# Expert-weight casts issued as half-size transfers in the second half of each step, with none in the last step

## The diff under test

Each cast of 128 rows becomes two transfers of 64 rows, 48 in all. They are events of their own now, where they hung on the query pieces of GpSimd before. Step 0 issues eight halves, each of steps 1 to 4 seven, steps 5 and 6 six each, all in the second half of these steps (from the first norm of the next chunk on), and step 7 none. The wait ahead of the second stage counts twice as many transfers.

```diff
+    casts = [("cast", i, 0) for i in range(6 * NE)]
     for c in range(NCH):
...
+        def cast(count):
+            ev.extend(casts[:count])
+            del casts[:count]
+
...
             a(("specB", 0), ("prod", 0), ("scan", 0), ("g", 0))
+            cast(2)
...
-            a(("specA", 2), ("scan", 1), ("g", 1), ("specB", 2), ("prod", 2), ("specA", 3), ("scan", 2),
-              ("g", 2), ("specB", 3))
+            a(("specA", 2), ("scan", 1), ("g", 1))
+            cast(2)
+            a(("specB", 2), ("prod", 2), ("specA", 3), ("scan", 2), ("g", 2), ("specB", 3))
+            cast(2)
             b(("tp1", 0), ("tp1", 1), ("tp1", 2), ("tp1", 3))
+            cast(2)
...
             b(("st1", 1), ("nm1", 0))
+            cast(1)
             scatter(per)
...
             b(("st1", 2), ("nm1", 1))
+            cast(1)
             scatter(per)
...
             b(("st1", 3), ("nm1", 2))
+            cast(1)
             scatter(per)
...
             b(("nm1", 3))
+            cast(1)
             scatter(per)
             f(("down", 0))
             b(("tp1", 0))
+            cast(1)
...
             b(("tp1", 1))
+            if c <= 4:
+                cast(1)
             scatter(per)
             f(("down", 2))
             b(("tp1", 2))
+            cast(1)
             scatter(per)
...
-            rows = slice((i // 3) * 128, (i // 3 + 1) * 128)
-            pool.dma_start(out=eb_d[i % 3][rows, :], in_=ew_dr[i % 3][rows, :]
-                           ).then_inc(eb_out[i % 3], 16)
+            rows, kind = slice(i // 6 * 128 + i % 2 * 64, i // 6 * 128 + i % 2 * 64 + 64), i // 2 % 3
+            pool.dma_start(out=eb_d[kind][rows, :], in_=ew_dr[kind][rows, :]
+                           ).then_inc(eb_out[kind], 16)
...
             elif kind == "g" and a < 3:
                 query(pool, tick, TMPP[:, :], c, a, pool_g)
-                cast_expert(c * 3 + a)
+            elif kind == "cast":
+                cast_expert(c)
...
-                    pool.wait_ge(eb_out[i], 16 * NE)
+                    pool.wait_ge(eb_out[i], 32 * NE)
```

More of the change, by code:

```diff
@@ L1175, in gpsimd_prog @@
             rstd(t, dve_var1, t + 1, pool_rs1)
-        cast = 0
         for kind, c, a in EVENTS:
```

## What the kernel has to compute

```python
x = x + attn(layernorm(x))            # x: (8, 4096, 1024) f32
x = x + ffn(layernorm(x))

def attn(x):
    q, k, v = x @ Wq.T, x @ Wk.T, x @ Wv.T
    mem = cumsum(fft(k) * fft(v), axis=-2)
    return ifft(mem * conj(fft(q))).real

def ffn(x):                           # E = 8 experts, 2 per token, F = D = 1024
    shared = (silu(x @ sw_gate) * (x @ sw_up)) @ sw_down
    w = renormalised top-2 of softmax(x @ gate_w)
    routed = sum over e of w[:, e] * ((silu(x @ ew_gate[e]) * (x @ ew_up[e])) @ ew_down[e])
    return shared + routed
```

## Baseline

| what | value |
|---|---|
| median of three runs | 1971.72 us (1946.54 to 1986.4) |
| the profiled execution's own time | 1962.66 us |
| span of the profiled core (1, the slowest) | 1961.1 us; the cores 1924.1 to 1961.1 |
| TensorE matmul | 1703.1 us busy, 87% |
| VectorE | 822.0 us, 42% |
| GpSimd | 624.7 us, 32% |
| ScalarE | 493.9 us, 25% |
| GpSimd's DMA queue (software_dynamic) | 265.48 MB, 66.4% of 16 engines |
| SyncE's DMA queue (hardware_dynamic) | 58.19 MB, 14.2% of 16 engines |

### One profiled run, no edit

The page is one execution under the profiler, slowest core; times in us unless marked ns, Lnnn a source line. Parts: engine busy times, 40 slices in busy tenths (PEclk is TensorE's granted clock), DMA queues, the critical chain, the costliest instruction groups (busy, mean ns, idle before and its releaser), DMA issues.

```text
span 1961.1 us, 26222 instructions; the slowest of 8 cores (1924.1 to 1961.1 us)
## 1 busy us (share of the span) xinstructions
PE 1703.1 (87%) x9238; PEld 849.4 (43%) x9238; DVE 822.0 (42%) x1315; ACT 493.9 (25%) x712; POOL 624.7 (32%) x636
## 2 busy tenths in 40 slices
PE   4879999989997099898549989998999998999897
PEld 1334444444443044343214454544464545454454
DVE  4458586777665158585222212221222221222222
ACT  2634243333332033232102112211121211221120
POOL 0154242423624015174031342242234223323321
PEclk9889999999998599999779999998999998999999
DMA  9998949484989858459985788978878878887885
GB/s 291 219 146 112 145 92 141 93 117 102 90 64 110 97 97 95 89 60 88 83 142 186 198 233 248 237 214 250 227 205 242 233 216 222 242 230 217 222 239 101
DMA packets 51232, 325.35 MB, mean 166 GB/s; under 512 B 11128, under 2 KB 11384, under 8 KB 38528
## 3 DMA queue, kind: packets, MB, share of 16 engines
q0 software_dynamic: 34048, 265.48, 66.4%
q1 hardware_dynamic: 17056, 58.19, 14.2%
HBM read 317.81 MB, written 117.77 MB: 222 GB/s over the span
## 4 chain that ended last, share of the span: by engine, by line
PE 62%; DVE 16%; another core or an unknown queue 12%; issue 4%; ACT 2%; DMA 1%; SPq 1%; POOL 1%; DVEq 0%; ACTq 0%; POOLq 0%
PE PB L466 23%; PE PA L466 21%; PE PCD L466 12%; PE PE L466 4%; DVE X L867 2%; DVE TMPV L777 2%; DVE PROD L776 1%; DMA XLNTA<-wv 1%; DVE STATS L817 1%; DVE MEM L851 1%; DVE X L869 1%; DVE STATS L818 1%; DVE X L870 1%; PE PE L473 1%
## 5 line engine op out<-in xcount | busy, mean ns | idle before, releaser
L466 PE MATMUL PCD<-XLNTA,M 128*128 128x512 bf16 x1024 | 239.3, 388 | 20.8 <-ACT XLNTA L665 12.3
L1149 POOL DMA_INDIRECT XLN<-xl,TAB x78 | 78.2, 1003 | 514.6 <-DMA TAB<-t,TI 342.7
L1048 DVE TENSOR_TENSOR HU<-SSB,PB 128x512 bf16<-128x512 bf16 (+1 forms) x128 | 78.4, 612 | 301.5 <-PE PB L466 215.5
L1048 DVE TENSOR_TENSOR HU<-SSB,PA 128x512 bf16<-128x512 bf16 (+1 forms) x128 | 78.3, 612 | 290.6 <-PE PA L466 141.4
L712 ACT ACTIVATE SSB<-PA 128x512 bf16<-128x512 f32 (+1 forms) x128 | 68.5, 535 | 512.8 <-PE PA L466 355.0
L466 PE MATMUL PA<-XLNTB,SH 128*128 128x512 bf16 x512 | 122.5, 393 | 74.0 <-ACT SSB L712 53.8
L1117 POOL TENSOR_TENSOR RSTD<-VE,METAC 128x1 f32<-128x1 f32 x64 | 37.3, 583 | 458.3 <-DVE VE L820 458.1
L466 PE MATMUL PB<-XLNTB,RING 128*128 128x512 bf16 (+1 forms) x768 | 157.5, 359 | 9.6 <-DVE YR L1107 6.7
L466 PEld LDWEIGHTS PCD<-XLNTA,M 128*128 128x128 bf16 x1024 | 101.1, 100 | 143.7 <-issue 32.9
L466 PE MATMUL PA<-XLNTB,RING 128*128 128x512 bf16 (+1 forms) x768 | 155.2, 355 | 3.7 <-issue 1.6
L466 PE MATMUL PA<-XT,RING 128*128 128x512 bf16 (+1 forms) x768 | 136.8, 332 | 19.4 <-ACT SSB L712 10.7
(11 more groups left out here) (222 smaller groups left out, 2358.3 us busy)
## 6 DMA issues: line engine op xcount, KB each, us to landing
X<-x SPq DMA_DIRECT2D x32, 512.0 KB, 16.5
ebg<-ewg POOLq DMA_DIRECT2D x8, 2048.0 KB
ebu<-ewu POOLq DMA_DIRECT2D x8, 2048.0 KB, 33.9
ebd<-ewd POOLq DMA_DIRECT2D x8, 2048.0 KB, 39.7
y<-X SPq DMA_DIRECT2D x32, 512.0 KB, 8.0
xl<-XLN SPq DMA_DIRECT2D x32, 256.0 KB, 3.5
X<-wq SPq DMA_DIRECT2D x4, 1024.0 KB, 15.6
SH<-wk SPq DMA_DIRECT2D x4, 1024.0 KB, 27.1
```

Source lines behind the costliest of these rows:

```text
L466: i = pe.matmul(out, l, r, start=(k == 0), stop=(k == len(parts) - 1))
L1048: v.tensor_tensor(HU[:, fm * TC:fm * TC + cols], SSB[:, 0:cols], PAIR[fm % 2][:, 512:512 + cols], OP.mult).then_inc(dve_hu, 1)
L1149: pool.indirect_dma_start(out=xslot(t), out_offset=None, in_=xl_d[:, :], in_offset=bass.IndirectOffsetOnAxis(ap=tab(s)[:, 2 * t:2 * t + 1] ...
```

## Measured

Faster: a run takes 0.93% less time than it did.

The changed kernel took 1944.45 us (median), the kernel before 1964.95 us in the same comparison: a ratio of 0.9907, 95% interval 0.9879 to 0.9936. It is faster by 0.9%, about 18 us, where 58 were forecast. The medians are of all executions, while the ratios leave out those in which the cores of one die (four of the eight) ran at a lowered clock, and of the one profile taken in such an execution, that of the run with casts put back into the last step, only cores 0 to 3, on the other die, are used.

What follows compares the result with a forecast made beforehand. The prediction took TensorE to bound the first stage wherever transfers arrive in time; gains of 24 us in step 7 and 34 in step 5 take 58 us off the profiled 1962.66, giving 1905 us, between 1865 and 1955.

Steps and rivals of the forecast that it cites:

- TensorE sets the pace unless transfers come late: First stage: matmuls set step length when transfers arrive in time, as in step 2, 94.60 us of matmuls in 99 us.
- The long step 5 is a transfer queue that does not drain, filled by casts and scatters together: Step 5, 159 us with 99.07 us of matmuls: undrained transfers delay row loads and normed-row stores; excess about 60 us.
- Of step 5's excess of 60 us, 34 are gained: Step 5: a first half free of new casts gains 34 us, though late step 4 casts run on and scatters stay.
- The other steps have almost nothing to give: First-stage steps other than 5 and 7: almost no gain; step 2's excess over its matmuls is 4 us.
- The strongest way to the other side: Late casts hit result stores every step; six steps stall about 15 us each, about 2029 us; chance 0.06 slower by over 2%.
- The last step gains 24 us without its casts: Step 7, 154 us with 121.64 us of matmuls: losing its three casts brings it near 130 us, a gain of 24.
- The sum: Whole kernel: 24 us from step 7 plus 34 from step 5, 58 us off the profiled 1962.66.

## Review

### Why the prediction failed: step 4 gave the gain of step 5 back

The main cause of the small gain: the second half of the steps was the better place for step 5, which became shorter by 34 us (160 to 126), but the seventh half-size cast of step 3, issued with six others right before the result stores, made step 4 longer by 29 us (101 to 130). With six such casts a step instead of seven, still in the second half, step 4 took 100 us and step 5 121; with the seventh put back in step 3 alone, step 4 took 119 us, on a chip on which the changed kernel took 120. The scatters of step 4 have their part in it: with all seven halves, but the scatters held back, step 4 took 100 us.

- *TensorE sets the pace unless transfers come late.* Right. Steps 2 and 3 took 206.9 us together against 206.5 before, although the row loads there now start 36 to 38 us behind the first result store, where they started 12 us behind it.
- *The long step 5 is a transfer queue that does not drain, filled by casts and scatters together.* Right. With the scatters held back until step 6, steps 4 and 5 of the changed kernel took 100 and 101 us instead of 130 and 126. With the casts taken out of both, step 5 took 102 us and step 4 111.
- *Of step 5's excess of 60 us, 34 are gained.* Right. That the size came out to the microsecond is luck: 34.3 us in one pair of profiles, 25.5 in a second pair from another chip. It is the place in the step that does it: with the same halves, as many in each step, issued in the first half of the step, step 5 took 159 us again.
- *The other steps have almost nothing to give.* This is the step that failed: it put the other steps at nothing. They had little to give, but step 4 had something to lose: 29.0 us in one pair of profiles, 19.0 in the other. The prediction let casts issued late in step 4 run into step 5, and did not ask what those issued late in step 3 do to step 4. There the chain on SyncE's queue is: result stores land in 37 us instead of 6, so the row loads that take their place start late; the last of them goes out 84 us behind the first store, and the stores of normed rows, in order behind the loads, later still; ScalarE's next norm waits for those stores, 37 us in step 4, where it had not waited before.
- *The strongest way to the other side: late casts delay the row loads by 36 us in every step, and six steps stall by 15 us.* The first half of it came true in kind: in steps 2, 3, 4 and 6 the row loads started 35 to 38 us behind the first result store (on the profiled core), where they had started 12 to 13 us behind it, so some 24 us later, not 36. The stall did not follow from it, since a step has slack. In steps 2 and 3, where no scatters ran beside them, the loads were all out 66 and 68 us behind the first store, in time; in step 4, with the first scatters, it was 84 us, and late. Nor does the last load decide alone: in step 6, with hardly a scatter, it went out at 82 us, yet the normed rows' stores behind it landed in 7 us, where they took 22 to 38 in step 4, and the step was no longer than before.
- *The last step gains 24 us without its casts.* Right in kind, mis-sized, and put in the wrong place. Step 7 itself did not become shorter (117.5 to 119.8 us, from the first result store of step 6 to that of step 7); the window of 154 us from which the 24 were taken ended 57 us behind that last store, and so held part of what follows. There, in the tail up to the first routed expert, lies the gain: 99.6 to 81.8 us. Step 7 and tail together gained 15.5 us, in the second pair 15.2. In the tail the first table's load waits for the scatters, which are queued behind the casts: GpSimd waited 42.3 us for them before and 24.2 after, mean of the eight cores, while the rest of the way to the first routed matmul took 50.2 and 50.3, so in the mean the shorter wait is the whole gain of the tail. With casts put back into the last step the wait came back in full on cores 0 to 3 (44.7 us; 42.9 before, 24.8 after), but only 4.3 of the 10.5 us that step 7 and tail had gained on these cores did, since the stretch behind it took 46 us instead of 61. So the wait is caused by the casts; what it is worth by itself stays open. Part of the gain seems to be lost again: the second stage took 6.8 us more, 8.8 in the second pair. All of it is on cores 4 to 7 (923.1 to 937.0 us; 919.5 and 919.1 on the others), where GpSimd's wait for scatters ahead of the next table grew from 24.4 to 36.0 us; whether that is the reason was not tried.
- *The sum.* Forecast -24 - 34 = -58 us. Measured in the profiles: -15.5 (last step and tail), -34.3 (step 5), +29.0 (step 4), +6.8 (second stage), -0.6 elsewhere: -14.6 in the mean span, and -18 us (0.9907) in the timed runs.

The scatters' part in the stall has a counterpart in the Trainium skill. Its page "DMA: Bandwidth & Descriptors" (section Specifications) says that a transfer needs 512 B or more for line rate, and that the engine reads, modifies and writes below that. A scatter here writes 128 pairs of 4-byte words, far below; that holding 24 of them back took 54 us from two steps agrees with small writes being dear beside casts, but no run shows the mechanism, and without casts the same scatters left the DMA engines 0.29 busy.

### What to carry to other kernels

When a bulk transfer is moved within a loop, follow what it now stands in front of on to the next iteration: here the burst met the stores that free buffers, and on an in-order queue their lateness became that of the loads, and of the stores behind the loads. Count the slack of each iteration by when the last load goes out and the stores behind it land, not by the first load, and look for the iteration in which something else already fills the queues, for there one transfer more turns slack into a stall. And see on the issuing engine's own timeline when it issues: a place between pieces of other engines holds nothing back.

### What the runs showed of the hardware that was not expected

- Casts and small scatters together kept the DMA engines longer than the two alone, by the time that their packets took. With casts and no scatters step 5 had a DMA share of 0.80 over 102 us (82 us), with scatters and no casts 0.29 over 100 us (29 us), row traffic counted in both; with both it had 1.03 over 123 us, or 127 us, more than the sum of 111 us.
- One half-size cast more (1 MB written) ahead of four result stores of 512 KB moved the last of the dependent row loads by 21 us, from 62 to 84 us behind the first store (worked out from two timelines of core 1, on two chips: 496.96 - 434.66 and 516.59 - 432.88).
- Result stores of 512 KB took 36.8 us to land right behind five casts of 1 MB written that another queue had issued within 3 us, and 5.7 us (median) where the last cast had been issued 34 us earlier (kernel before, 402.13 and 435.93 us).
